# One unit's exponentials moved from ScalarE to VectorE, as a polynomial, in an attention kernel

## What was changed

In the last group of the fifth stretch (`(4, 3)`), the unit of key tile 2 is not sent to ScalarE. VectorE computes its 1024 exponentials per partition in nine passes: the scores times log2(e) times the scale, cut off below (this pass frees the score slot); the whole part by adding and subtracting a large number; the fraction; the whole part moved into the exponent field of a float; five multiply-and-add passes of a polynomial of degree five, the last of which multiplies by the power. The passes work in the storage of `qone`. `PASS_TABLE` places them at 0, 4, 4, 4, 7, 9, 11, 11 and 12 units after the unit's own scores, each behind the jobs of its place, and the values product of the unit is issued 16 units after its scores. The unit is a block of its own, so the other thirteen units of its group are paired anew. The counts that engines wait for are by the order of issue now. The places of the jobs in the second to the sixth stretch are changed as well.

```diff
 ONE_ONE = float(np.array([0x3F803F80], np.uint32).view(np.float32)[0])
 
 
+TO_BINARY = SCALE * float(np.log2(np.e))
+LEAST_POWER = -116.0
+TO_WHOLE = 1.5 * 2.0 ** 23
+LEAD = 0x3AAE0480
+STEPS = (7.2877702713012695, 41.80860137939453, 180.9373016357422, 522.0861206054688, 753.2113037109375)
+NPASS = 4 + len(STEPS)
+
+
 SLOTS = ((0, 0), (0, 1), (1, 0), (1, 1), (0, 2), (2, 0))
 SHIFT = len(SLOTS)
 SHIFT_ROWS = 3
...
 SWAPPED_PREPS = 3
 
 
-def group_work(t0, tiles, last):
+def group_work(t0, tiles, last, by_dve):
 
     if tiles == 4:
-        return ([[("full", kt, (0,)), ("full", kt, (1,))] for kt in range(t0 + 1)]
+        old = [[[("low", kt, (0, 1))], [("high", kt, (0, 1))]] if kt == by_dve
+               else [[("full", kt, (0,)), ("full", kt, (1,))]] for kt in range(t0 + 1)]
+        return ([block for blocks in old for block in blocks]
                 + [[("ends", t0 + 1, (0,)), ("ends", t0 + 1, (1,))], [("mid", t0 + 2, (0, 1))]])
     wide = [("wide", kt, (0, 1)) for kt in range(t0 + 1)] + [("half", t0 + 1, (0, 1))]
+    rest = [unit for unit in wide if unit[1] != by_dve]
     if last:
-        wide = wide[-2:] + wide[:-2]
-    return [wide[n:n + 2] for n in range(0, len(wide), 2)]
+        rest = rest[-2:] + rest[:-2]
+    blocks = [rest[n:n + 2] for n in range(0, len(rest), 2)]
+    if by_dve is not None:
+        blocks.insert(by_dve // 2, [wide[by_dve]])
+    return blocks
+
+
+GROUPS_BY_DVE = {
+    (4, 3): 2,
+}
 
 
 WOVEN = 1
...
 NEW_KEYS_UNIT = {next(n for n, u in enumerate(UNITS) if u["i"] == i and u["diagonal"]): p for i, p in NEW_PREP.items()}
 
 
+UNITS_BY_ACT = [u for u, unit in enumerate(UNITS) if not unit["by_dve"]]
+UNITS_BY_DVE = [u for u, unit in enumerate(UNITS) if unit["by_dve"]]
+BUFFER = {u: n % NPB for n, u in enumerate(UNITS_BY_ACT)}
+LAST_IN_BUFFER = {u: UNITS_BY_ACT[n - NPB] for n, u in enumerate(UNITS_BY_ACT) if n >= NPB}
+PASS_TABLE = {
+    (4, 3): (0, 4, 4, 4, 7, 9, 11, 11, 12),
+}
+AFTER_TABLE = {
+    (4, 3): 16,
+}
+VALUES_OF_DVE_AFTER = {u: AFTER_TABLE[UNITS[u]["i"], UNITS[u]["g"]] for u in UNITS_BY_DVE}
+PASS_PLACES = {u: PASS_TABLE[UNITS[u]["i"], UNITS[u]["g"]] for u in UNITS_BY_DVE}
+PASSES_AT = {}
+for k, u in enumerate(UNITS_BY_DVE):
+    for n, place in enumerate(PASS_PLACES[u]):
+        PASSES_AT.setdefault(u + place, []).append((k, n))
+
+
 def blocks_by_unit():
 
 
     due = {}
     for b, block in enumerate(BLOCKS):
-        due.setdefault(block["units"][-1] + (LAG if b else FIRST_LAG), []).append(b)
+        u = block["units"][-1]
+        due.setdefault(u + (VALUES_OF_DVE_AFTER[u] if block["by_dve"] else LAG if b else FIRST_LAG), []).append(b)
     return due
+
+
+ISSUE_ORDER = [b for _, due in sorted(blocks_by_unit().items()) for b in due]
+ISSUED = {b: n for n, b in enumerate(ISSUE_ORDER)}
+for b, block in enumerate(BLOCKS):
+    of_group = [ISSUED[other] for other, o in enumerate(BLOCKS) if (o["i"], o["g"]) == (block["i"], block["g"])]
+    block["first"], block["last"] = ISSUED[b] == min(of_group), ISSUED[b] == max(of_group)
+    assert not (block["by_dve"] and (block["first"] or block["last"]))
 
 
 def pieces(unit_kind):
...
 )
 PLACES = (
     (0, 0, 2, 2, 2),
-    (0, 1, 1, 3, 6, 6, 7, 11, 15, 15),
-    (6, 9, 10, 11, 12, 18, 22, 23, 25, 30, 34, 37, 40),
-    (3, 3, 5, 8, 11, 19, 26, 31, 34, 34, 35, 39, 40, 44, 46, 50, 50, 51, 54, 61, 61, 62, 68, 72),
-    (7, 8, 10, 10, 12, 17, 19, 24, 27, 27, 33, 37, 40),
-    (3, 6, 9, 11, 15, 18, 21, 24, 27, 33, 33, 34, 38, 41, 43, 46, 46, 50, 53, 56),
+    (0, 0, 0, 3, 4, 6, 8, 10, 14, 14),
+    (2, 6, 6, 11, 12, 18, 19, 19, 23, 30, 31, 35, 39),
+    (0, 0, 8, 8, 11, 19, 22, 30, 32, 32, 35, 38, 38, 42, 44, 48, 52, 53, 54, 57, 57, 57, 67, 72),
+    (8, 9, 13, 13, 15, 17, 19, 24, 27, 27, 33, 33, 39),
+    (0, 5, 9, 11, 15, 19, 21, 25, 27, 33, 37, 37, 43, 43, 43, 45, 45, 51, 53, 57),
 )
 
 
...
         ps = ctx.enter_context(nc.psum_tensor("ps", [P, NS, 2, CH], F32))
         po = ctx.enter_context(nc.psum_tensor("po", [P, CH], F32))
         pm = ctx.enter_context(nc.psum_tensor("pm", [P, CH], F32))
+
+        work = qone[:, :, :, :].bitcast(F32).rearrange("p e n q -> p (e n q)")
+
+        def work_part(n):
+
+            return work[:, n * 2 * CH:(n + 1) * 2 * CH]
+
+        def dve_result(k):
+            return work_part(2 + k % 2)
+
+        def probabilities(u):
+
+            if UNITS[u]["by_dve"]:
+                return dve_result(UNITS_BY_DVE.index(u))
+            return pbuf[:, BUFFER[u], :]
+
+        def wait_for_slot(engine, u):
+
+            if UNITS[u]["by_dve"]:
+                engine.wait_ge(dve_taken, UNITS_BY_DVE.index(u) + 1)
+            else:
+                engine.wait_ge(exp_ready, EXPS_THROUGH[u])
 
         def first_bank(p, name):
 
...
             act.wait_ge(left_over, 3)
             nc.scalar.copy(parts[:, 1, 1, local(1)], rest[:, 1, local(1)]).then_inc(query_parts, 1)
             for u, unit in enumerate(UNITS):
-                act.wait_ge(scores_ready, u + 1)
-                if u >= NPB:
-
-                    act.wait_ge(block_done, UNITS[u - NPB]["block"] + 1)
-                width = 2 * P if unit["kind"] == "half" else CH
-                probs = pbuf[:, u % NPB, :].rearrange("p (b q) -> p b q", b=2)
-                nc.scalar.activation(probs[:, :, 0:width], ps[:, SLOT[u], :, 0:width],
-                                     ACT.Exp, scale=SCALE).then_inc(exp_ready, 1)
+                if not unit["by_dve"]:
+                    act.wait_ge(scores_ready, u + 1)
+                    if u in LAST_IN_BUFFER:
+                        act.wait_ge(block_done, ISSUED[UNITS[LAST_IN_BUFFER[u]]["block"]] + 1)
+                    width = 2 * P if unit["kind"] == "half" else CH
+                    probs = probabilities(u).rearrange("p (b q) -> p b q", b=2)
+                    nc.scalar.activation(probs[:, :, 0:width], ps[:, SLOT[u], :, 0:width],
+                                         ACT.Exp, scale=SCALE).then_inc(exp_ready, 1)
                 if u in COPIES_AT:
                     copy_product(*COPIES_AT[u])
                 for n in JOBS_AT.get(u, ()):
...
                 tile, nt = PIECES[i]
                 first = (tile - FINISHES[f][0]) * P // SQ
                 mine = slice(first, first + nt * P // SQ)
-                dve.wait_ge(block_done, block_index + 1)
+                dve.wait_ge(block_done, ISSUED[block_index] + 1)
                 nc.vector.transpose(oq[:, g, mine, :].rearrange("p b r -> p (b r)"),
                                     po[:, output(i, g, 0, nt * P)]).then_inc(o_free, 1)
                 dve.wait_ge(o_free, i * NG + g + 1)
...
                 if n in FED:
                     nc.vector.engine_nop().then_inc(job_fed, 1)
 
+            def exp_pass(k, n):
+
+                u = UNITS_BY_DVE[k]
+                power, whole, value = work_part(0), work_part(1), dve_result(k)
+                if n == 0:
+                    dve.wait_ge(scores_ready, u + 1)
+                    nc.vector.tensor_scalar(power, ps[:, SLOT[u], :, :].rearrange("p b q -> p (b q)"), TO_BINARY,
+                                            LEAST_POWER, ALU.mult, ALU.max).then_inc(dve_taken, 1)
+                    dve.wait_ge(dve_taken, k + 1)
+                elif n == 1:
+                    then(nc.vector.tensor_scalar(whole, power, TO_WHOLE, TO_WHOLE, ALU.add, ALU.subtract))
+                elif n == 2:
+                    then(nc.vector.tensor_tensor(power, power, whole, ALU.subtract))
+                elif n == 3:
+                    then(nc.vector.tensor_scalar(whole.bitcast(I32), whole, 2.0 ** 23, float(LEAD), ALU.mult, ALU.add))
+                elif n == 4:
+                    if k >= 2:
+                        dve.wait_ge(block_done, ISSUED[UNITS[UNITS_BY_DVE[k - 2]]["block"]] + 1)
+                    then(nc.vector.scalar_tensor_tensor(value, power, STEPS[0], power, ALU.add, ALU.mult))
+                elif n < NPASS - 1:
+                    then(nc.vector.scalar_tensor_tensor(value, value, STEPS[n - 4], power, ALU.add, ALU.mult))
+                else:
+                    nc.vector.scalar_tensor_tensor(value, value, STEPS[-1], whole, ALU.add,
+                                                   ALU.mult).then_inc(dve_exp_ready, 1)
+
             def end_of_chunk():
 
                 f, nt = NFINISH - 1, END_TILES
...
                         evacuate(b)
                 for n in JOBS_AT.get(u, ()):
                     take(n)
+                for k, n in PASSES_AT.get(u, ()):
+                    exp_pass(k, n)
             for u in range(len(UNITS), len(UNITS) + LAG):
                 for b in due.get(u, ()):
                     if BLOCKS[b]["last"]:
...
                 unit = UNITS[u]
                 i, g, kt = unit["i"], unit["g"], unit["kt"]
                 if LAST_IN_SLOT[u] is not None:
-                    pe.wait_ge(exp_ready, LAST_IN_SLOT[u] + 1)
+                    wait_for_slot(pe, LAST_IN_SLOT[u])
                 if u == FIRST_IN_SPARE:
```

(41 more changed lines are left out.)

## The program it belongs to

```python
q, k, v = split(layernorm(x) @ w_qkv)          # 16 heads of 8
q, k = rope(q), rope(k)
attn = softmax(where(causal, q @ k.T * 8 ** -0.5, min))
x = x + (attn @ v) @ w_out
y = layernorm(x)
gate = softmax(y @ router_W.T + router_b)      # 6 experts, best 2 kept, weights summing to 1
x = x + y @ base_W.T + base_b + shared low-rank path + gated routed low-rank paths
```

## Baseline

| | |
|---|---|
| time, median of 3 | 296.04 us (295.94 to 296.11) |
| span of the profiled execution | 294.4 us |
| TensorE (PE) busy | 277.8 us, 94% |
| ScalarE (ACT) busy | 270.2 us, 92% |
| VectorE (DVE) busy | 139.4 us, 47% |
| GpSimd (POOL) busy | 64.8 us, 22% |
| chain that ended last | PE 51%, ACT 26%, issue 14%, DVE 7% |
| granted TensorE clock, mean | 0.998 |

### Profiler output for the unedited kernel

How to read it: one execution, slowest core, us unless ns; L and a number is a source line. 1 busy time by engine, 2 the same in 40 slices (tenths; PEclk the granted TensorE clock), 3 DMA queues, 4 the chain that set the end, 5 groups by cost and what they waited for, 6 DMA issues and landing times.

```text
span 294.4 us, 7507 instructions
## 1 busy us (share of the span) xinstructions
PE 277.8 (94%) x2995; PEld 104.0 (35%) x2995; DVE 139.4 (47%) x420; ACT 270.2 (92%) x310; POOL 64.8 (22%) x138
## 2 busy tenths in 40 slices
PE   7978988999999999999999999999999999999996
PEld 2844332212222222132233124445433435434444
DVE  6876957686051558516171036522113262326055
ACT  8778899899999999999998999999999998999921
POOL 3546465423403021040030121010101010103002
PEclk9999999999999999999999999999999999999999
DMA  6343443004610000000000700001000000000000
GB/s 199 108 118 98 128 117 104 0 3 108 175 41 2 4 0 2 0 0 2 2 0 24 211 20 2 2 2 38 0 3 2 2 3 19 18 2 2 21 0 18
DMA packets 15400, 11.81 MB, mean 40 GB/s; under 512 B 2097, under 2 KB 14370, under 8 KB 15362
## 3 DMA queue, kind: packets, MB, share of 16 engines
q1 hardware_dynamic: 14738, 10.71, 13.2%
q0 software_dynamic: 192, 0.39, 0.5%
q10 hardware_dynamic: 432, 0.20, 0.3%
HBM read 3.95 MB, written 1.05 MB: 17 GB/s over the span
## 4 chain that ended last, share of the span: by engine, by line
PE 51%; ACT 26%; issue 14%; DVE 7%; ACTq 0%; DVEq 0%
ACT pbuf L773 25%; PE po L1251 23%; PE ps L1225 14%; PE ps L1379 3%; PE pm L1267 1%; PE pm L1261 1%; PE pm L1313 1%; PE pm L1273 1%; PE pm L1319 1%; PE pm L1327 1%; PE ps L1267 1%; DVE rest L866 1%; DVE rot L873 1%; DVE xn L491 1%; PE pm L1323 1%
## 5 line engine op out<-in xcount | busy, mean ns | idle before, releaser
L773 ACT ACTIVATE pbuf<-ps 128x1024 f32<-128x1024 f32 (+1 forms) x280 | 253.5, 1074 | 7.0 <-PE ps L1225 6.0
L1251 PE MATMUL po<-pbuf,va 128*9 128x256 f32 (+3 forms) x1792 | 143.8, 426 | 1.3 <-DVE oq L846 1.0
L1225 PE MATMUL ps<-qst,kst 64*128 64x256 bf16 (+3 forms) x888 | 97.0, 298 | 7.8 <-ACT pbuf L773 3.7
L691 POOL TENSOR_SCALAR_AFFINE_SELECT pbuf<-pbuf 128x256 f32<-128x256 f32 (+1 forms) x104 | 47.7, 481 | 193.6 <-ACT pbuf L773 192.9
L1225 PEld LDWEIGHTS ps<-qst,kst 64*128 64x128 bf16 x888 | 30.2, 94 | 106.2 <-ACT pbuf L773 79.7
L1251 PEld LDWEIGHTS po<-pbuf,va 128*9 128x9 f32 x1792 | 35.2, 89 | 55.4 <-issue 33.6
L846 DVE STREAM_TRANSPOSE oq<-po 128x256 f32<-128x256 f32 (+1 forms) x24 | 12.9, 538 | 63.6 <-PE po L1251 63.3
L866 DVE TENSOR_TENSOR rest<-pm,sinT 32x512 f32<-32x512 f32 x16 | 11.0, 687 | 0.3
L1014 DVE TENSOR_TENSOR xs<-pm,xs 128x512 f32<-128x512 f32 (+1 forms) x4 | 2.5, 624 | 12.7 <-PE pm L1327 12.7
L813 DVE BATCH_NORM_STATS2 stats<-xs 128x6 f32<-128x128 f32 x32 | 7.1, 281 | 2.5 <-DMA xs<-x_dram 1.4
L1267 PE MATMUL ps<-xnT,wqkv 128*128 128x256 f32 (+1 forms) x24 | 7.9, 458 | 0.3 <-ACT xnT L722 0.3
(11 more groups left out here) (163 smaller groups left out, 198.4 us busy)
## 6 DMA issues: line engine op xcount, KB each, us to landing
qst<-parts SPq DMA_DIRECT2D x18, 128.0 KB, 2.7
kst<-parts SPq DMA_DIRECT2D x18, 128.0 KB, 2.5
xs<-x_dram SPq DMA_DIRECT2D x4, 256.0 KB, 3.5
cosT<-rope_c_dram SPq DMA_DIRECT2D x3, 256.0 KB, 4.0
sinT<-rope_s_dram SPq DMA_DIRECT2D x3, 256.0 KB, 4.2
out_dram<-xs SPq DMA_DIRECT2D x3, 256.0 KB, 2.3
kst<-parts SPq DMA_DIRECT2D x8, 64.0 KB, 2.2
qst<-parts SPq DMA_DIRECT2D x7, 64.0 KB, 2.4
```

The source lines that it names most:

```text
L691: ins = nc.gpsimd.affine_select(out=edge, in_=edge, compare_op=ALU.is_ge, fill=0.0, base=0, pattern=[[0, edge.shape[1]], [1, P]], channel_ ...
L773: nc.scalar.activation(probs[:, :, 0:width], ps[:, SLOT[u], :, 0:width], ACT.Exp, scale=SCALE).then_inc(exp_ready, 1)
L1225: ins = nc.tensor.matmul(ps[:, SLOT[u], e, place:place + n], side(kst, e)[:, g * 2 + pair, key:key + P], side(qst, e)[:, g * 2 + pair, q:q ...
L1251: ins = nc.tensor.matmul(po[32 * j:32 * j + DH + 1, output(i, g, q0, n)], va[:, kt, g * GH + j, :], pbuf[:, u % NPB, at:at + n], start=blk ...
```

## A guess before measuring

ScalarE was taken to pace the fifth stretch's last group, with TensorE having slack: 296.04 - 0.93 for the exponential + 0.2 for lost backlog, moved jobs zero, gave 295.3 us, range 294.4 to 296.3.

## Timing with the edit

About level: a run takes 0.45% more time than it did.

The changed kernel takes 297.55 us, the median of seven executions (296.10 to 298.76); the kernel before took 295.98 us beside it (295.94 to 296.15). The ratio is 1.0045, with a 95% interval of 1.0024 to 1.0065: slower. The seven executions fall apart by the mean granted TensorE clock: two at 1.0 took 296.10 and 296.11 us, four at 0.994 took 297.19 to 297.87 us, and one at 0.987 took 298.76 us. The profiled execution is one of the two at full clock, with a span of 294.3 us, so its page does not show the loss at first sight. (Mean clock means the granted clock averaged over the whole execution, 1.0 being the full 2.4 GHz.)

What follows compares the result with a forecast made beforehand.

Steps and rivals of the forecast that it cites:

- the moved jobs of the other stretches count zero, give or take 0.4 us: Stretches other than the fifth: jobs move by a few units each, ScalarE nearly full there too; zero, give or take 0.4 us.
- one exponential fewer in a stretch that ScalarE paces, minus 0.93 us: Last group of fifth stretch, 211 to 225 us: ScalarE loses one 128x1024 exponential while TensorE has slack; minus 0.93 us.
- nine passes in about 11 us at most, the first near 212.5 us, the last ending at 224.5 to 225.5 us: VectorE's idle 10.4 us before the transpose at 225.18: passes of at most about 1.25 us each nearly fill it.
- TensorE may stand a microsecond for the result, and 0.2 us of it is lost: Near 224 us: TensorE waits about a microsecond, three score banks hold ScalarE up, 0.2 us lost in the crowded stretch behind.
- The rival: End of that group: queued 1.25 us passes, TensorE waits 2 us or more, ScalarE runs dry; 296.8 us; chance of slower 0.17.

Runs made afterwards that it cites:

- the run with the longer hole: Changed kernel plus 8 idle TensorE products ahead of its accumulator wait, mistakenly waiting for a job behind the transpose, so TensorE stood 6.43 us: 304.37 us, ratio 1.0275.

## Looking back

### Why the prediction was wrong

**Outright.** The kernel became slower through one number among the moved jobs, not through the polynomial. The layer-norm statistics of a later chunk were moved from place 6 to place 2 of the third stretch, in VectorE's in-order program ahead of the transpose that empties the accumulator. Their input was still landing. VectorE waited 1.72 us for the DMA, TensorE 1.79 us for the transpose, ScalarE 0.90 us for scores; and in five of seven executions TensorE's granted clock, averaged over the execution, was lower (0.994 or 0.987, against 1.0). The changed kernel took 297.55 us against 295.98. With that number put back it took 295.59 us against 296.13; with that number alone moved in the kernel before, that kernel took 297.76 us against 296.13.

**The sum in its measured terms**, each as a median against the kernel before beside it. All of the change but that number: -0.54 us. The stall: with TensorE kept busy in the hole the kernel stood at +0.30 us, so the stall is +0.84 us. The clock: the changed kernel stood at +1.57 us, so it is +1.27 us. The three comparisons were made in three sessions, and the one with TensorE kept busy on another chip than the one with the number put back, so this split alone would not carry much. The executions of single runs give nearly the same. At full clock the changed kernel stood at +0.12 us, which makes the stall +0.66 and the clock +1.45 us; with the job moved alone in the kernel before, the full-clock executions stood at +1.03 us, and those at 0.994 another 1.27 us above them. A longer stall in the executions of lower clock would be part of that last difference, since none of them was profiled. So the stall is 0.7 to 1.0 us, and what goes with the lower clock 1.3 to 1.5 us.

**The step: the moved jobs of the other stretches count zero, give or take 0.4 us.** This step failed, and it decided the sign: one of these jobs cost 2.1 us, 0.84 of stall and 1.27 with the clock. The diff moved 53 jobs, and I took the lot as noise. For the other 52 that was right: without their moves the kernel took 295.78 us, with them and the one job put back 295.59 us. Each move changes which wait stands ahead of which in an in-order engine. The one that mattered could have been read from the trace before: VectorE ran the last transpose at 45.42 us, with the statistics behind it at 47.23, and the 256 KB input, issued at 42.5 us, took 4.5 us to land in that trace, until about 47 us (3.1 us in the trace after the change, until 45.8 us). A job that needs it and stands ahead of that transpose stops VectorE.

**The step: one exponential fewer in a stretch that ScalarE paces, minus 0.93 us.** This term was mis-sized. The direction was right, the size was not: where the unit was taken out, the next exponential started only 0.30 us earlier. I read the pace from 213 to 220 us, and the unit lies at 211 us, where TensorE has just worked off the jobs of the layer before and its scores are only a little ahead. With the unit four places later on VectorE instead (in one pass in place of nine, and the early job put back), the start of the next exponential moved by 0.79 us and the kernel took 295.03 us against 296.00; how much of that time is due to the eight passes fewer is open. So with three score slots ScalarE starts earlier only by the lead that TensorE has at that unit. With all job places left as before, the polynomial unit gave 295.78 us against 296.13 (ratio 0.9990, 0.9980 to 1.0000), which fits 0.30 us, though the interval just reaches no change.

**The step: nine passes in about 11 us at most, the first near 212.5 us, the last ending at 224.5 to 225.5 us.** Nearly right: 10.0 us, seven passes of 1.23 us and two of 0.69, ending at 224.05. The first came at 210.94 us, 1.6 us earlier than I thought and 2.3 us ahead of the transpose. The two fast ones read one operand and write, both in SBUF; the pass that reads PSUM and those with two tensor operands take 1.23 us. The Trainium skill, page "VectorE: DVE Perf Modes", section "What auto-detection actually checks", says that an operation with a single source runs at double rate where source and destination are in SBUF, and that one with two sources does so only on 16-bit data; by that rule, the trace agrees (0.69 against 1.23 us).

**The step: TensorE may stand a microsecond for the result, and 0.2 us of it is lost.** It did not stand. The products of this unit started at 224.65 us, 0.6 us after the last pass, with no wait for VectorE:

```profile
224.65 0.12 PEld L1356 LDWEIGHTS po<-qone,va 128*9 128x9 f32 x8 [0.21 <-issue]
224.65 0.62 PE L1356 MATMUL po<-qone,va 128*9 128x256 f32 x8
```

**The rival: late passes hold up the accumulator, and with badly moved jobs the time is 296.8 us.** The right kind of wait in the wrong place. "Badly moved jobs" stood there as words, with no job and no price of its own. The accumulator was freed late, but by a statistics job at 46 us, not by passes at 224 us. The 2.1 us of stall and clock that one moved job cost stood in no term.

**The clock** stood in no term either. In the kernel before it was 0.998 or above in every execution whose clock is at hand; in the profiled one the missing 0.002 lies in the last microsecond (0.52 in the slice from 293.5 to 294 us, TensorE's last matmul having ended at 291.8), where it costs no matmul anything. With the job early it was 0.994 or lower in five of seven executions; with the job moved alone in the kernel before, 0.994 in five of ten; with TensorE kept busy in the hole by idle products, never below 0.999 in ten. In an execution whose hole was 6.43 us long, the trace shows the fall from 1.0 to 0.50 (2.4 to 1.2 GHz) late in the slice that ends at 48 us, after the last matmul had ended at 46.21, and slow matmuls until 58 us. The Trainium skill, page "TensorE: Matmul & The Clock Gate", Part 1, says that the gate has two levels and sets them by how busy the array has been of late; with that, this trace agrees (0.50 and 1.0). The same part says that one and the same kernel differs from run to run in how many matmuls get the lower clock, since the gate runs free of the kernel's start; with that the split of the executions agrees (five of seven). The ends of two traces differ in the same way: in the kernel before the clock fell less than 2 us after the last matmul, and in the changed kernel's profile, whose last matmul ended at 291.6 us, it was still 1.0 at 294.3. What stays open: no profiled execution of the changed kernel itself caught the fall, so its place at 46 to 48 us is inferred from the run with the longer hole. And the run with idle products was made on another chip than the one with the job moved alone, where five of ten executions lost clock; that the chip rather than the products kept the clock up is not ruled out.

### What to carry to other kernels

Where a diff moves many jobs of an in-order engine, check for each the arrival of its input against the time of what now stands behind it; a job that waits for a DMA must not stand ahead of the operation that frees an accumulator. A bottleneck engine that loses one of its jobs gains only as much as its feeder is ahead at that very place (0.30 of 0.93 us here): read the lead there, not the pace a few microseconds later. When the times of a kernel split into two groups, put the granted clock of each execution beside its time, since the profile may be of the lucky kind.

### What the runs showed of the hardware that was not expected

That a stall as short as this one would go with a lower clock was not expected. In the slice of 46 to 48 us of the changed kernel's profile, an execution at full clock, TensorE was busy 0.21 us, against 1.76 us before, and five of seven executions lost clock. With idle products of 128x512 in the hole, 1.46 us of them in the profile, the clock was 0.999 or above in all ten executions, on another chip.

The executions with the lower clock cost 1.1 to 2.7 us more than the two at full clock (297.19 to 298.76 against 296.10 us), more than the stall itself (0.7 to 1.0 us).
